# Linear attention with each head's scores and state products on its own rows of the array, and the output product of the last unit behind them

## The chip, the core and the metric

The kernel runs on one core of a Trainium2 chip. The time is the device time of one execution in microseconds (us). A core has TensorE (PE in the profile; its weight loads are PEld), VectorE (DVE), ScalarE (ACT), GpSimd (POOL) and DMA queues issued by SyncE (SP). Each engine runs its own instructions in order and waits on semaphores for the others. PSUM has eight banks, each with 512 f32 columns in 128 partitions.

## What is computed

One transformer block over x of 32 x 256 x 128: an adaptive layer norm, a gated linear attention, and a feed-forward part with its own attention and four experts. The change touches the gated linear attention alone. It has 4 heads with 32 key and 64 value features, in chunks of 64 positions:

```python
def step(Hst, inp):
    qi, ki, vi, bi = inp
    qg = qi * jnp.exp(bi) * scale
    kg = ki * jnp.exp(-bi)
    o_inter = jnp.einsum('bhcd,bhde->bhce', qg, Hst)
    A = jnp.einsum('bhtd,bhsd->bhts', qg, kg) * causal
    o_intra = jnp.einsum('bhts,bhse->bhte', A, vi)
    b_last = bi[:, :, -1:, :]
    kH = ki * jnp.exp(b_last - bi)
    H_new = jnp.exp(b_last).transpose(0, 1, 3, 2) * Hst + jnp.einsum('bhcd,bhce->bhde', kH, vi)
    return (H_new, o_inter + o_intra)
...
rms = jnp.sqrt(jnp.mean(o * o, axis=-1, keepdims=True) + EPS)
o_n = o / rms * g_norm_w
g = (x @ Wg).reshape(B, L, H, dv)
o = o_n * g * jax.nn.sigmoid(g)
return o.reshape(B, L, H * dv) @ Wo
```

## The kernel before

`linear_attention` goes over 16 units of two batches (512 positions, four tiles of 128). The engines' programs are written out by hand; each unit is one call of `body(u)` on each engine, the middle ones in a loop, and semaphores with a count per unit link them. A unit overlaps the next one and the last one: its body holds steps of units u-1, u, u+1 and u+2.

On TensorE a unit is: queries and keys (L544, L546), values and gate (L550, into banks 4 to 7), transposes of the next unit's normed rows (L511), the next unit's forget gate z (L518, bank 1), transposes of kH (L558), the scores (L564), the chunks' state products U (L575, 24 small ones on tiles of 64 rows and 32 columns), transposes of the last unit's output (L526), scores times values (L584), the last unit's output product y (L538, bank 1), and the states' part (L593), which adds to the same banks 4 and 5 and ends the unit's o.

The features of all heads lie side by side in the 128 partitions of qg and kg, 32 to a head. A product over all 128 rows would mix the heads. So VectorE makes `qg_bd` (L425), four copies of qg with the other heads' rows set to zero, and one score product takes 128 rows and 512 columns (4 heads of 128 positions) for each tile. In the same way `state_bd` (L459) holds each state four times with the other heads' rows at zero.

On VectorE the body is: qg, kg, kH (L412 to L420), qg_bd (L425), sg (L429, needs ScalarE's tanh tg), the next unit's g_m (L379), the last unit's normed output og2 (L396), the four masks att (L437), the statistics of unit u+2 (L362, L367), the state recurrence (L447, L452), state_bd, the gate's sums g_g and g_cum (L385, L389), xn of unit u+2 (L373), the last unit's gated output yg (L403, needs y), og (L472) and the sums of squares ss (L475). ScalarE does eb and enb (L292), hT (L275), v_sb (L307), tg (L309), kHt (L311), the gate's logarithms (L282 to L286), oT (L298) and sq (L319, needs o). GpSimd takes the inverse roots and adds yg to x. The values and gate product L550 of the next unit waits for og, since both use banks 4 to 7.

In the profile's names og2 is printed as og, and numbers at a name's end are left out.

Of the kernel before, what the change touches and what calls it, by code (L numbers as in the profile page):

```python
# [24 lines left out]
GH, GK, GV, CH = 4, 32, 64, 64  # L25
DV = GH * GV
UB = 2
# [23 lines left out]
def shape_constants():  # L51

    half = MD // 2
    pos = np.arange(T, dtype=np.float32)
    freq = (np.float32(1.0) / np.float32(10000.0) ** (np.arange(half, dtype=np.float32) / np.float32(half))).astype(np.float32)
    ang = (pos[None, :] * freq[:, None]).astype(np.float32)
    cos, sin = np.cos(ang).astype(np.float32), np.sin(ang).astype(np.float32)
    rope_cos = np.repeat(np.concatenate([cos, cos]), MH, axis=0)
    rope_sin = np.repeat(np.concatenate([-sin, sin]), MH, axis=0)
    ident = np.eye(P, dtype=np.float32)  # L60
    s, t = np.arange(P)[:, None], np.arange(P)[None, :]
    chunk_causal = ((s <= t) & (s // CH == t // CH)).astype(np.float32)
    above = np.where(t > s, -1e30, 0.0).astype(np.float32)
    scan_keep = np.tile((np.arange(UN) % CH != 0).astype(np.float32), (P, 1))
    head_of_row = (np.arange(P)[:, None] // GK == np.arange(GH)[None, :]).astype(np.float32)
# [6 lines left out]
    return {"rope_cos": rope_cos, "rope_sin": rope_sin, "ident": ident, "chunk_causal": chunk_causal,  # L72
            "above": above, "scan_keep": scan_keep, "head_of_row": head_of_row, "first_of_four": first_of_four,
            "before": before, "region0": region0, "multiples": multiples, "tile_no": tile_no}


def linear_attention(nc, a, x_res, ident, mhalf, rowmod_dram, consts_in, later):
# [3 lines left out]
    with ExitStack() as ctx:  # L81
        def sb(name, shape, dt=F32):
            return ctx.enter_context(nc.sbuf_tensor(name, shape, dt))

        def sem(name):
# [4 lines left out]
        head_of_row = sb("head_of_row_sb", [P, GH])  # L90
# [40 lines left out]
        qg_bd = sb("qg_bd", [P, UT, GH, P])  # L131
        att = sb("att", [P, UT, GH, P])
        state = sb("state", [P, UB, NCH - 1, GV])
        state_bd = sb("state_bd", [P, UB * (NCH - 1), GH, GV])
# [27 lines left out]
            "kH_ready", "qbd_ready", "kHT_ready", "kHt_ready", "A_ready", "att_ready", "U_ready", "H_step", "H_ready", "bd_ready",  # L162
            "o_ready", "sq_ready", "og_ready", "ss_ready", "ss_eps", "rrms_ready", "og2_ready", "oTp_ready",
            "oT_ready", "y_ready", "yg_ready", "x1_ready")}
        PER = {"ln1_stats": UT, "ln1_mean": UT, "xn_ready": UT, "hT_ready": UB, "vg_ready": UT, "A_ready": UT,
               "att_ready": UT, "qbd_ready": GH, "H_step": 3}
# [9 lines left out]
        def apart(eng):  # L176


            eng.sem_inc(own_step, 1)

        block = ctx.enter_context(nc.Block())

        CONST_LOADS = [
            (ident, "ident"), (chunk_causal, "chunk_causal"), (scan_keep, "scan_keep"), (head_of_row, "head_of_row"),
# [80 lines left out]
        def _(act):  # L265
# [35 lines left out]
            def body(u, first=False, last=False):  # L301
# [17 lines left out]
                act.activation(sq[:, :, :], PS[:, 4:6, :].rearrange("p k (h v) -> p (k h) v", v=GV), ACT.Square)\  # L319
# [13 lines left out]
        def _(dve):  # L333
# [73 lines left out]
            def body(u, first=False, last=False, ends=False):  # L407
# [14 lines left out]
                wait(dve, "qg_ready", u)  # L422
                wait(dve, "A_ready", u - 1)
                for h in range(GH):
                    dve.tensor_scalar(qg_bd[:, :, h, :], qg[:, :].rearrange("p (j t) -> p j t", j=UT),  # L425
                                      head_of_row[:, h:h + 1], None, ALU.mult).then_inc(S["qbd_ready"], 1)
# [3 lines left out]
                                         op0=ALU.add, op1=ALU.mult).then_inc(S["sg_ready"], 1)  # L430
                if not last:
                    gate_min(u + 1)
                if not first:
                    normed_output(u - 1)
                for j in range(UT):
                    wait(dve, "A_ready", u, j + 1)
                    dve.tensor_tensor(att[:, j, :, :], PS[:, 4 + j, :].rearrange("p (h t) -> p h t", h=GH),  # L437
                                      chunk_causal[:, :].unsqueeze(1).broadcast_to([P, GH, P]), ALU.mult)\
                       .then_inc(S["att_ready"], 1)
# [8 lines left out]
                for c in (1, 2):  # L448
                    wait(dve, "H_step", u, 1 if c == 1 else 2)
                    for i in range(UB):  # L450
# [5 lines left out]
                        if i == UB - 1:  # L456
# [4 lines left out]
                                  .broadcast_to([P, UB * (NCH - 1), GH, GV]),  # L461
                                  head_of_row[:, :].unsqueeze(1).unsqueeze(3)
                                  .broadcast_to([P, UB * (NCH - 1), GH, GV]), ALU.mult).then_inc(S["bd_ready"], 1)
# [4 lines left out]
                if not first:  # L468
# [3 lines left out]
                dve.tensor_tensor(og[:, :, :], PS[:, 4:6, :].rearrange("p k (h v) -> p (k h) v", v=GV),  # L472
                                  sg[:, :, :].rearrange("p j (h v) -> p (j h) v", v=GV), ALU.mult).then_inc(S["og_ready"], 1)
# [21 lines left out]
        def _(pe):  # L495
# [46 lines left out]
            def body(u, first=False, last=False):  # L542
# [9 lines left out]
                if not last:  # L552
                    normed_T(u + 1)
                    gate_z(u + 1)
# [27 lines left out]
                for j in range(UT):  # L582
                    for h in range(GH):
                        pe.matmul(PS[:, 4 + j // 2, (j % 2) * DV + h * GV:(j % 2) * DV + (h + 1) * GV],  # L584
                                  att[:, j, h, :], v_sb[:, j, h * GV:(h + 1) * GV],
                                  start=(j % 2 == 0 and h == 0), stop=False, skip_group_check=True)
                if not first:
                    output(u - 1, last)
                wait(pe, "bd_ready", u)
                for i in range(UB):  # L590
                    for c in range(1, NCH):
                        j, half = i * TB + c // 2, c % 2
                        mm = pe.matmul(PS[half * CH:(half + 1) * CH, 4 + j // 2, (j % 2) * DV:(j % 2 + 1) * DV],  # L593
                                       qg[:, i * T + c * CH:i * T + (c + 1) * CH], state_bd[:, i * (NCH - 1) + c - 1, :, :],
                                       start=False, stop=True, skip_group_check=True)
                mm.then_inc(S["o_ready"], 1)

# [1201 lines left out]
```

## Time and profile before

| | us |
|---|---|
| median of 3 runs | 1374.25 (1372.28 to 1376.09) |
| profiled execution | 1373.22 |
| span of the profiled execution, first to last instruction | 1371.0 |

| engine | busy us | share of the span |
|---|---|---|
| TensorE | 1076.1 | 78% |
| TensorE weight loads | 770.8 | 56% |
| VectorE | 969.5 | 71% |
| ScalarE | 642.8 | 47% |
| GpSimd | 658.1 | 48% |

The linear attention lies in the first 440 us or so, the feed-forward part behind it. A span is read from the first instruction's start to the last one's end; the profiled execution took 2.2 us more than its span. Shares of the whole span mix the two parts, so the reading goes by stretches of the attention alone.

### The profile page before, as it was taken

To read this page: it belongs to the slowest core of one execution; us is meant where nothing else is said; L and a number is where in the kernel's file an instruction comes from. 1 tells how busy PE (TensorE), PEld (TensorE's weight loads), DVE (VectorE), ACT (ScalarE), POOL (GpSimd) and SP (SyncE) were. 2 spreads that over 40 slices of the span, in tenths; PEclk is the share of its full clock that TensorE was granted. 3 is DMA by queue.
4 is the path that set the end of the run, shared out by engine and by line. 5 is a ranking of instruction groups with operands and counts; after the bars stand their busy time and mean duration, and the time that the engine had idled before them with its cause. 6 is when DMAs were issued, how large, how long until landed. Compare 5 with 4: busy or idle time off the path is not lost.

```text
span 1371.0 us, 34018 instructions
## 1 busy us (share of the span) xinstructions
PE 1076.1 (78%) x9664; PEld 770.8 (56%) x9664; DVE 969.5 (71%) x2464; ACT 642.8 (47%) x1553; POOL 658.1 (48%) x1056
## 2 busy tenths in 40 slices
PE   3778888888875378888888888888888873999950
PEld 1456455454644246565566656666566552999950
DVE  2858788777874478887887877887887733555547
ACT  2433444545341236566565656656556551444420
POOL 0522222122222547677677777777676553344420
PEclk9889999999997589999999999999999995999985
DMA  7100000000000354434434434434443401221138
GB/s 215 37 5 5 8 4 8 4 8 4 4 8 4 74 113 105 94 90 101 93 91 95 102 85 92 104 89 92 99 96 87 82 11 30 56 57 54 57 89 245
DMA packets 112770, 92.43 MB, mean 67 GB/s; under 512 B 12739, under 2 KB 104547, under 8 KB 109318
## 3 DMA queue, kind: packets, MB, share of 16 engines
q1 hardware_dynamic: 108358, 82.75, 25.6%
q0 software_dynamic: 4352, 8.96, 2.0%
q8 instruction: 28, 0.46, 0.1%
q14 instruction: 32, 0.26, 0.1%
HBM read 51.44 MB, written 39.44 MB: 66 GB/s over the span
## 4 chain that ended last, share of the span: by engine, by line
PE 18%; issue 14%; POOL 12%; DVE 8%; DMA 7%; ACT 6%; SPq 1%; POOLq 1%; ACTq 1%; DVEq 0%
PE PS L1745 5%; PE PS L1732 5%; ACT pexp L1138 4%; DMA qs<-negmax_dram 3%; POOL rt L1058 3%; POOL rows_dram L1105 2%; POOL pexp L1036 2%; PE PS L1742 1%; DVE nm L1278 1%; ACT parts L1150 1%; PE PS L1534 1%; DMA rt<-rowmod_dram 1%; DMA o_sb<-y_dram 1%; PE PS L1557 1%; PE PS L1521 1%
## 5 line engine op out<-in xcount | busy, mean ns | idle before, releaser
L1278 DVE TENSOR_REDUCE nm<-PS 128x2 f32<-128x512 f32 (+1 forms) x384 | 255.6, 684 | 76.5 <-PE PS L1574 43.4
L1138 ACT ACTIVATE pexp<-PS 128x512 f32<-128x512 f32 x384 | 214.0, 592 | 115.5 <-PE PS L1534 71.6
L1036 POOL TENSOR_SCALAR_AFFINE_SELECT pexp<-pexp 128x512 f32<-128x512 f32 x256 | 164.0, 641 | 111.3 <-ACT pexp L1138 110.4
L1121 POOL DMA_INDIRECT y_dram<-rt,to x68 | 66.7, 980 | 103.4 <-ACT rt L1237 80.5
L1557 PE MATMUL PS<-pexp,v 128*32 128x256 f32 (+1 forms) x2048 | 110.4, 333 | 1.3 <-ACT o_sb L1144 0.9
L1582 PE MATMUL PS<-ks,qs 128*128 128x256 bf16 x512 | 99.4, 277 | 0.0
L1534 PE MATMUL PS<-qs,ks 128*128 128x256 bf16 x512 | 83.0, 278 | 12.3 <-DMA qs<-negmax_dram 11.0
L1577 PE MATMUL PS<-above_sb,ident_b 128*128 128x256 bf16 x256 | 71.7, 280 | 23.8 <-DVE nm L1278 20.7
L221 POOL TENSOR_SCALAR ln_ve<-ln_mv 128x4 f32<-128x4 f32 x16 | 3.7, 230 | 168.5 <-DVE ln_mv L367 168.5
L564 PE MATMUL PS<-qg_bd,kg 128*128 128x512 f32 x128 | 59.1, 604 | 26.9 <-DVE sg L429 25.1
L1557 PEld LDWEIGHTS PS<-pexp,v 128*32 128x32 f32 x2048 | 53.8, 109 | 45.3 <-issue 19.2
L1745 PE MATMUL PS<-pexp 128*128 128x128 f32 x544 | 76.7, 285 | 0.0
L1105 POOL DMA_INDIRECT rows_dram<-a,row_at x64 | 65.0, 1015 | 23.1 <-issue 19.8
L1732 PE MATMUL PS<-o_sb,pexp 128*128 128x128 f32 x544 | 75.2, 281 | 0.0
L237 POOL TENSOR_TENSOR x_res<-x_res,yg 128x512 f32 (+1 forms) x16 | 20.3, 1266 | 108.8 <-DVE yg L403 108.8
L1150 ACT ACTIVATE parts<-rt 128x256 bf16<-128x256 f32 x64 | 26.7, 416 | 97.6 <-POOL rt L1058 97.5
L1242 ACT ACTIVATE pexp<-PS 128x512 f32<-128x512 f32 x68 | 40.6, 597 | 59.6 <-PE PS L1745 45.3
L550 PE MATMUL PS<-wvg,hT 128*128 128x512 f32 x128 | 60.8, 619 | 9.7 <-DVE og L472 9.7
L1475 DVE COPY pexp<-w 128x512 f32 x68 | 32.7, 481 | 49.8 <-PE PS L1745 34.2
L1745 PEld LDWEIGHTS PS<-pexp 128*128 128x128 f32 x544 | 67.3, 195 | 0.0
L1732 PEld LDWEIGHTS PS<-o_sb,pexp 128*128 128x128 f32 x544 | 66.1, 192 | 0.4
L319 ACT ACTIVATE sq<-PS 128x1024 f32<-128x1024 f32 x16 | 16.4, 1025 | 103.9 <-PE PS L593 103.9
(235 smaller groups left out, 2901.4 us busy)
## 6 DMA issues: line engine op xcount, KB each, us to landing
parts_dram<-parts SPq DMA_DIRECT2D x64, 192.0 KB, 2.1
qs<-parts_dram SPq DMA_DIRECT2D x32, 384.0 KB
ks<-parts_dram SPq DMA_DIRECT2D x32, 384.0 KB
parts_dram<-parts SPq DMA_DIRECT2D x64, 128.0 KB, 1.8
pexp<-rows_dram SPq DMA_DIRECT2D x68, 64.5 KB, 1.8
mod_bc<-rowmod_dram SPq DMA_DIRECT2D x32, 128.0 KB
parts_dram<-parts SPq DMA_DIRECT2D x64, 64.0 KB, 1.5
o_sb<-y_dram SPq DMA_DIRECT2D x16, 256.0 KB, 3.8
```

The source lines that it names most:

```text
L550: pe.matmul(PS[:, 4 + j, :], hT[:, j * P:(j + 1) * P], wvg[:, :], start=True, stop=True)\
L1036: pool.affine_select(out=buf, in_=buf, compare_op=ALU.is_ge, fill=0.0, base=0, pattern=[[0, 4], [1, P]], channel_multiplier=-1).then_inc(S ...
L1105: pool.indirect_dma_start(rows_dram[:, :], bass.IndirectOffsetOnAxis(row_at[:, t:t + 1], 0), a2[s.par][:, t, :], None).then_inc(rows_out, 16)
L1121: pool.indirect_dma_start(y_dram[:, :], bass.IndirectOffsetOnAxis(to[n.c % 4][:, 0:1], 0), ys[n.c % 4][:, :], None).then_inc(y_out[n.c % 4 ...
L1138: act.activation(pexp[:, hg % 2, x * 512:(x + 1) * 512], PS[:, PB[g % 2], :], ACT.Exp, scale=float(MD) ** -0.5).then_inc(S["prob_ready"], 1)
L1278: dve.tensor_reduce(to, PS[:, XB[g % 2], :].rearrange("p (h k) -> p h k", h=heads), AX.X, ALU.max, negate=True)\
L1534: mm = pe.matmul(bank[:, c * T:(c + 1) * T], k[:, 4 * hg + 2 * x + c, 0:P], q[:, 4 * hg + 2 * x + c, :], start=True, stop=True)
L1557: mm = pe.matmul(PS[32 * c:32 * c + 32, OB, o], v1[s.par][:, kt, rd, e, c, :], pexp[:, hg % 2, pr], start=(kt == 0 and e == 0), stop=(kt = ...
L1577: pe.matmul(bank.rearrange("p (h k) -> p h k", h=2)[:, :, P:2 * P], ident_b[:, :], above[:, :].unsqueeze(1).broadcast_to([P, 2, P]), start ...
L1582: mm = pe.matmul(bank[:, c * T:(c + 1) * T], q[:, h, P:2 * P], k[:, h, :], start=False, stop=True, skip_group_check=True)
L1732: mm = pe.matmul(bank, hidT[n.par][:, m, :], w2_now[n.par][:, m, :], start=False, stop=(m == HT - 1))
L1745: mm = pe.matmul(PS[:, HB[n.par], m * P:(m + 1) * P], w1_now[n.par][:, m * P:(m + 1) * P], xsT[n.par][:, :], start=False, stop=True, skip_ ...
```

## The change

- The scores: `qg_bd` is gone. Each head multiplies its own 32 rows of kg and qg, 128 columns at a time, 16 products in place of 4; head h writes bank 4+h. The tiles of one head thus lie side by side in one bank.
- The masks come one for each head, straight behind sg on VectorE, ahead of g_m and og2. They wait for all scores.
- Scores times values go head by head, each head behind its own mask, ahead of the last unit's output transposes. They write o with heads 0 and 1 in bank 4 and heads 2 and 3 in bank 5; sq and og read it in that order.
- `state_bd` holds each state twice instead of four times, and the states' part multiplies 64 rows (two heads) and 128 columns at a time, 12 products in place of 6, the two row halves into two banks.
- The transposes of kH go ahead of the next unit's gate product z.
- The last unit's output product goes behind the states' part.

```diff
@@ VectorE
-                wait(dve, "qg_ready", u)
-                wait(dve, "A_ready", u - 1)
-                for h in range(GH):
-                    dve.tensor_scalar(qg_bd[:, :, h, :], qg[:, :].rearrange("p (j t) -> p j t", j=UT),
-                                      head_of_row[:, h:h + 1], None, ALU.mult).then_inc(S["qbd_ready"], 1)
...
+                wait(dve, "A_ready", u)
+                for h in range(GH):
+                    dve.tensor_tensor(att[:, :, h, :], PS[:, 4 + h, :].rearrange("p (j t) -> p j t", j=UT),
+                                      chunk_causal[:, :].unsqueeze(1).broadcast_to([P, UT, P]), ALU.mult)\
+                       .then_inc(S["att_ready"], 1)
                 if not last:
                     gate_min(u + 1)
                 if not first:
                     normed_output(u - 1)
-                for j in range(UT):
-                    wait(dve, "A_ready", u, j + 1)
-                    dve.tensor_tensor(att[:, j, :, :], PS[:, 4 + j, :].rearrange("p (h t) -> p h t", h=GH),
...
-                                  .broadcast_to([P, UB * (NCH - 1), GH, GV]),
-                                  head_of_row[:, :].unsqueeze(1).unsqueeze(3)
+                                  .broadcast_to([P, UB * (NCH - 1), 2, GV]),
+                                  second_of_two[:, :].unsqueeze(1).unsqueeze(3)
...
-                dve.tensor_tensor(og[:, :, :], PS[:, 4:6, :].rearrange("p k (h v) -> p (k h) v", v=GV),
-                                  sg[:, :, :].rearrange("p j (h v) -> p (j h) v", v=GV), ALU.mult).then_inc(S["og_ready"], 1)
+                dve.tensor_tensor(pairs_of_heads(og), PS[:, 4:6, :].rearrange("p k (j e) -> p k j e", j=UT),
+                                  sg[:, :, :].rearrange("p j (k e) -> p k j e", k=2), ALU.mult).then_inc(S["og_ready"], 1)
@@ TensorE
                     normed_T(u + 1)
-                    gate_z(u + 1)
                 wait(pe, "kH_ready", u)
                 wait(pe, "qg_ready", u)
                 for j in range(UT):
                     mm = pe.transpose(PS[:, 2, j * P:(j + 1) * P], kH[:, j * P:(j + 1) * P], ident[:, :])
                 mm.then_inc(S["kHT_ready"], 1)
+                if not last:
+                    gate_z(u + 1)
                 wait(pe, "v_ready", u)
                 wait(pe, "sg_ready", u)
-                wait(pe, "qbd_ready", u)
                 for j in range(UT):
-                    pe.matmul(PS[:, 4 + j, :], kg[:, j * P:(j + 1) * P], qg_bd[:, j, :, :].rearrange("p h t -> p (h t)"),
-                              start=True, stop=True).then_inc(S["A_ready"], 1)
+                    for h in range(GH):
+                        mm = pe.matmul(PS[:, 4 + h, j * P:(j + 1) * P], kg[h * GK:(h + 1) * GK, j * P:(j + 1) * P],
+                                       qg[h * GK:(h + 1) * GK, j * P:(j + 1) * P], start=True, stop=True,
+                                       skip_group_check=True)
+                mm.then_inc(S["A_ready"], 1)
...
-                wait(pe, "att_ready", u)
+                for h in range(GH):
+                    wait(pe, "att_ready", u, h + 1)
+                    for j in range(UT):
+                        pe.matmul(PS[:, 4 + h // 2, (2 * j + h % 2) * GV:(2 * j + h % 2 + 1) * GV],
+                                  att[:, j, h, :], v_sb[:, j, h * GV:(h + 1) * GV],
...
                 if not first:
                     output_T(u - 1)
...
-                if not first:
-                    output(u - 1, last)
                 wait(pe, "bd_ready", u)
+                apart(pe)
...
+                        for k in range(2):
+                            rows = slice(2 * k * GK, 2 * (k + 1) * GK)
+                            mm = pe.matmul(PS[half * CH:(half + 1) * CH, 4 + k, j * 2 * GV:(j + 1) * 2 * GV],
+                                           qg[rows, i * T + c * CH:i * T + (c + 1) * CH],
+                                           state_bd[rows, i * (NCH - 1) + c - 1, :, :],
+                                           start=False, stop=True, skip_group_check=True)
                 mm.then_inc(S["o_ready"], 1)
+                if not first:
+                    output(u - 1, last)
```

TensorE in the loop of the steady units, from the scores to the unit's end, before:

```order
L575 MATMUL PS<-v_sb,kHt 32x64 [waits kHt_ready]
L575 MATMUL PS<-v_sb,kHt 32x64 x23
L526 MATMUL PS<-ident_sb,og 128x128 [waits oT_ready,og2_ready,att_ready]
L526 MATMUL PS<-ident_sb,og 128x128 x7
L584 MATMUL PS<-v_sb,att 128x64 x16
L174 REGISTER_ALU [waits yg_ready,oT_ready]
L538 MATMUL PS<-wo,oT 128x128 [waits g_min]
L538 MATMUL PS<-wo,oT 128x128 x7
L593 MATMUL PS<-state_bd,qg 64x256 [waits bd_ready]
L593 MATMUL PS<-state_bd,qg 64x256 x5
```

The same place after the change, from the third head's values on (L583; before them stand L563 scores, L576 state products and the first two heads' values; L524 output transposes, L595 states' part, L536 output product):

```order
L583 MATMUL PS<-v_sb,att 128x64 [waits att_ready]
L583 MATMUL PS<-v_sb,att 128x64 x3
L173 REGISTER_ALU
L583 MATMUL PS<-v_sb,att 128x64 [waits att_ready]
L583 MATMUL PS<-v_sb,att 128x64 x3
L524 MATMUL PS<-ident_sb,og 128x128 [waits oT_ready,og2_ready]
L524 MATMUL PS<-ident_sb,og 128x128 x7
L595 MATMUL PS<-state_bd,qg 64x128 [waits bd_ready]
L595 MATMUL PS<-state_bd,qg 64x128 x11
L173 REGISTER_ALU [waits yg_ready,oT_ready]
L536 MATMUL PS<-wo,oT 128x128 [waits g_min]
L536 MATMUL PS<-wo,oT 128x128 x7
```

The output product stood between the values and the states' part and now stands last; the values stand in four groups, each behind a mask, ahead of the output transposes.

VectorE in the second unit, from kH to the state recurrence, before:

```order
L420 TENSOR_TENSOR kH<-kg,eb 128x512 [waits kHT_ready,kg_ready]
L425 TENSOR_SCALAR qg_bd<-qg,head_of_row_sb 128x4x128 [waits A_ready,qg_ready]
L425 TENSOR_SCALAR qg_bd<-qg,head_of_row_sb 128x4x128 x3
L429 SCALAR_TENSOR_TENSOR sg<-tg,PS 128x1024 [waits og_ready,tanh_ready]
L379 TENSOR_SCALAR g_m<-PS,gk_b 128x512 [waits g_abs]
L396 TENSOR_TENSOR og<-og,rrms 128x1024 [waits og_ready,rrms_ready]
L437 TENSOR_TENSOR att<-PS,chunk_causal_sb 128x512 [waits A_ready] x4
L362 BN_STATS ln_st<-x_res 128x6 [waits xn_ready]
```

And after (L427 sg, L431 masks, L457 state_bd):

```order
L423 TENSOR_TENSOR kH<-kg,eb 128x512 [waits kHT_ready,kg_ready]
L427 SCALAR_TENSOR_TENSOR sg<-tg,PS 128x1024 [waits og_ready,tanh_ready]
L431 TENSOR_TENSOR att<-PS,chunk_causal_sb 128x4x128 [waits A_ready]
L431 TENSOR_TENSOR att<-PS,chunk_causal_sb 128x4x128 x3
L382 TENSOR_SCALAR g_m<-PS,gk_b 128x512 [waits g_abs]
L399 TENSOR_TENSOR og<-og,rrms 128x1024 [waits og_ready,rrms_ready]
L365 BN_STATS ln_st<-x_res 128x6 [waits xn_ready]
L365 BN_STATS ln_st<-x_res 128x6 x3
```

The four qg_bd rows are gone, and the four masks moved ahead of g_m and of the last unit's normed output, both of which are now queued behind the wait for the scores.

## Rows read from the trace of the kernel before

**Rows 1.** The page of the profile: the span.
```profile
span 1371.0 us, 34018 instructions
```

**Rows 2.** Busy time by stretch, two units; columns: length, engines' busy time, granted clock, DMA.
```profile
126.90:150.80 23.90, 20.26 (x147) 12.75 (x146) 18.95 (x38) 10.94 (x15) 5.72 (x5) 1.00 0.02 5
...
365.90:389.80 23.90, 20.29 (x147) 12.75 (x146) 18.95 (x38) 10.94 (x15) 5.80 (x5) 1.00 0.02 5
```

**Rows 3.** Timeline, one steady unit: start, length, engine, line, operation [idle before <-releaser].
```profile
206.28 2.00 PE L538 MATMUL PS<-wo,oT 128*128 128x128 f32 x16
...
208.22 1.94 PE L593 MATMUL PS<-state_bd,qg 128*64 128x256 f32 x12
208.78 0.68 DVE L403 TENSOR_TENSOR yg<-PS,ga_bc 128x512 f32<-128x512 f32 x1
...
211.05 1.02 PE L546 MATMUL PS<-hT,wk 128*128 128x512 f32 x2
...
211.25 1.23 DVE L472 TENSOR_TENSOR og<-PS,sg 128x1024 f32<-128x1024 f32 x1 [1.80 <-ACT sq L319]
...
212.53 3.70 PE L550 MATMUL PS<-wvg,hT 128*128 128x512 f32 x8 [0.46 <-DVE og L472]
...
217.99 1.12 PE L518 MATMUL PS<-hT,w 128*128 128x512 f32 x2 [1.31 <-ACT hT L275]
...
218.95 0.60 PE L558 MATMUL PS<-ident_sb,kH 128*128 128x128 f32 x4
...
219.79 1.22 DVE L429 SCALAR_TENSOR_TENSOR sg<-tg,PS 128x1024 f32<-128x1024 f32 x1 [2.69 <-ACT tg L309]
...
220.93 0.75 DVE L379 TENSOR_SCALAR g_m<-PS,gk_b 128x512 f32<-128x512 f32 x1
...
221.25 3.69 PE L564 MATMUL PS<-qg_bd,kg 128*128 128x512 f32 x8 [1.71 <-DVE sg L429]
...
221.59 1.22 DVE L396 TENSOR_TENSOR og<-og,rrms 128x1024 f32<-128x1024 f32 x1
...
225.60 0.86 DVE L362 BATCH_NORM_STATS2 ln_st<-x_res 128x6 f32 x4
...
225.73 1.09 PE L526 MATMUL PS<-ident_sb,og 128*128 128x128 f32 x8
...
226.66 3.68 PE L584 MATMUL PS<-v_sb,att 128*128 128x64 f32 x32
...
228.13 1.76 DVE L459 TENSOR_TENSOR state_bd<-state,head_of_row_sb 128x1536 f32<-128x1536 f32 x1
229.81 0.69 DVE L385 TENSOR_TENSOR g_g<-g_m,g_l 128x512 f32<-128x512 f32 x1
```

**Rows 4.** Timeline of TensorE in the first unit.
```profile
44.59 0.72 PE L575 MATMUL PS<-v_sb,kHt 64*32 64x64 f32 x48
45.45 3.79 PE L584 MATMUL PS<-v_sb,att 128*128 128x64 f32 x32
```

**Rows 5.** The line of the state products: duration ns min/median/max, first and last start.
```profile
L575 PE MATMUL PS<-v_sb,kHt x768: 212/216/241, 44.6 to 414.9; 64*32 64x64 f32 x192
```

**Rows 6.** Busy time by stretch, columns as in rows 2.
```profile
54.00:58.00 4.00, 1.38 (x3) 0.68 (x4) 4.00 (x5) 1.00 (x2) 3.94 (x2) 1.00 0.00 0
...
217.20:221.20 4.00, 1.56 (x6) 0.80 (x6) 1.41 (x2) 3.97 (x7) 0.00 (x0) 1.00 0.00 0
...
736.70:740.70 4.00, 2.26 (x30) 1.38 (x29) 3.97 (x13) 1.29 (x5) 2.65 (x5) 1.00 0.17 41
```

**Rows 7.** Timeline of the third unit, TensorE at half clock from 75.1.
```profile
73.98 2.48 DVE L437 TENSOR_TENSOR att<-PS,chunk_causal_sb 128x512 f32<-128x512 f32 x4
...
76.52 1.97 PE L526 MATMUL PS<-ident_sb,og 128*128 128x128 f32 x8 [5.50 <-DVE att L437]
...
78.28 6.93 PE L584 MATMUL PS<-v_sb,att 128*128 128x64 f32 x32
...
85.00 3.73 PE L538 MATMUL PS<-wo,oT 128*128 128x128 f32 x16
```

More of the change, by code:

```diff
@@ L72, in shape_constants @@
     return {"rope_cos": rope_cos, "rope_sin": rope_sin, "ident": ident, "chunk_causal": chunk_causal,
-            "above": above, "scan_keep": scan_keep, "head_of_row": head_of_row, "first_of_four": first_of_four,
+            "above": above, "scan_keep": scan_keep, "second_of_two": second_of_two, "first_of_four": first_of_four,
             "before": before, "region0": region0, "multiples": multiples, "tile_no": tile_no}
@@ L89, in linear_attention @@
         scan_keep = sb("scan_keep_sb", [P, UN])
-        head_of_row = sb("head_of_row_sb", [P, GH])
+        second_of_two = sb("second_of_two_sb", [P, 2])
         wq = sb("wq", [D, P])
@@ L130, in linear_attention @@
         sg = sb("sg", [P, UT, DV])
-        qg_bd = sb("qg_bd", [P, UT, GH, P])
         att = sb("att", [P, UT, GH, P])
         state = sb("state", [P, UB, NCH - 1, GV])
-        state_bd = sb("state_bd", [P, UB * (NCH - 1), GH, GV])
+        state_bd = sb("state_bd", [P, UB * (NCH - 1), 2, GV])
         sq = sb("sq", [P, UT * GH, GV])
@@ L161, in linear_attention @@
             "q_ready", "k_ready", "vg_ready", "v_ready", "tanh_ready", "sg_ready", "qg_ready", "kg_ready",
[L162 removed]
+            "kH_ready", "kHT_ready", "kHt_ready", "A_ready", "att_ready", "U_ready", "H_step", "H_ready", "bd_ready",
             "o_ready", "sq_ready", "og_ready", "ss_ready", "ss_eps", "rrms_ready", "og2_ready", "oTp_ready",
             "oT_ready", "y_ready", "yg_ready", "x1_ready")}
[L165 to L166 removed]
+        PER = {"ln1_stats": UT, "ln1_mean": UT, "xn_ready": UT, "hT_ready": UB, "vg_ready": UT, "att_ready": GH,
+               "H_step": 3}
         def wait(eng, name, n, k=None):
@@ L179, in apart, with pairs_of_heads @@
             eng.sem_inc(own_step, 1)
+        def pairs_of_heads(x):
+            return x[:, :, :].rearrange("p (j k h) v -> p k j (h v)", j=UT, k=2)
         block = ctx.enter_context(nc.Block())
         CONST_LOADS = [
-            (ident, "ident"), (chunk_causal, "chunk_causal"), (scan_keep, "scan_keep"), (head_of_row, "head_of_row"),
+            (ident, "ident"), (chunk_causal, "chunk_causal"), (scan_keep, "scan_keep"), (second_of_two, "second_of_two"),
             (wq, "wq"), (wk, "wk"), (wvg, "wvg"), (w1t, "w1t"), (w2, "w2"), (gk_b, "gk_b"), (gnorm, "gnorm"),
@@ L578, in body @@
                 mm.then_inc(S["U_ready"], 1)
-                wait(pe, "att_ready", u)
+                for h in range(GH):
[3 more added lines that the diff above has]
+                                  att[:, j, h, :], v_sb[:, j, h * GV:(h + 1) * GV],
+                                  start=(j == 0 and h % 2 == 0), stop=False, skip_group_check=True)
                 if not first:
                     output_T(u - 1)
[L582 to L586, printed above, removed]
-                if not first:
-                    output(u - 1, last)
                 wait(pe, "bd_ready", u)
+                apart(pe)
                 for i in range(UB):
@@ L592, in body @@
                         j, half = i * TB + c // 2, c % 2
-                        mm = pe.matmul(PS[half * CH:(half + 1) * CH, 4 + j // 2, (j % 2) * DV:(j % 2 + 1) * DV],
-                                       qg[:, i * T + c * CH:i * T + (c + 1) * CH], state_bd[:, i * (NCH - 1) + c - 1, :, :],
-                                       start=False, stop=True, skip_group_check=True)
+                        for k in range(2):
[4 more added lines that the diff above has]
+                                           start=False, stop=True, skip_group_check=True)
                 mm.then_inc(S["o_ready"], 1)
+                if not first:
+                    output(u - 1, last)
             pe.wait_ge(setup_v, 10)
```

8 lines of the change are left out of this document (3 added, 5 removed).

## Prediction, made before the changed kernel was run

> **What bounds the kernel now.** I read the page's span [rows 1], then busy time by stretch, then one unit's timeline. The change touches only the linear attention, which runs 16 units of two batches; each steady one lasts 23.90 us, with TensorE at its full clock of 2.4 GHz [rows 2]. In the timeline [rows 3] one follows which operation starts as soon as another ends. From the value and gate product (L550, 212.53) the way goes over transposes, ScalarE's hT, v_sb and tg and VectorE's sg (ends 221.01) to the scores (L564, 221.25): 8.72 us, with TensorE idle for part of it. From there TensorE itself is the way: scores 3.7, state products (L575), transposes (L526) from 225.73, values (L584) 3.68, output projection (L538) 1.94, state part (L593) 1.94. Then sq on ScalarE and og on VectorE (211.25 to 212.48) release the next L550. VectorE is close behind: it ends state_bd at 229.89, TensorE asks for it at 232.1. So a saving on TensorE of more than about 2.2 us between scores and L593 meets VectorE's chain.
>
> **What the change does to a unit, at full clock.**
> The four masked copies qg_bd go. They stood in VectorE's wait for tg, before sg at 219.79 [rows 3], so this gives nothing. The gate product (L518) moves behind the kH transposes (L558). Before, z ran from 217.99 and the transposes after it; now the transposes run straight behind the xn transposes, and z still waits for hT and ends at about 219.1. Neither is late for the scores; 8.72 us stay. The constant load is smaller by two columns, nothing.
>
> Scores: 4 products of 512 columns over 128 rows become 16 of 128 columns over 32 rows, the heads on different rows and in different banks. Columns are as many (2048); if the four heads run at once, only a quarter of the time is spent. The nearest rows are the state products, 24 on tiles of 64x32 with 64 columns, two instructions each [rows 5]. They start at 44.59, and a product on the whole array starts behind them at 45.45 [rows 4]. An f32 instruction takes 0.43 us for 512 columns (3.7 us over 8 [rows 3]), so 48 of 64 columns one after another would be 2.6 us. They took 0.86, so different rows and columns really ran at once. For the scores this gives 3.43/4 = 0.86 us and about 0.3 for the last to land: **1.2 us**. Bounds: 1.0 (no tail beyond what the next product shows) and 3.9 (weight loads of 128 columns one behind the other, 32 at the 0.115 us of L584). The Trainium skill, TensorE: Matmul & The Clock Gate, section "Part 3: Packing small matmuls", has four row tiles at 3.07 times the speed; as an estimate from that page alone the scores would take 3.69/3.07 = 1.20 us. No run here shows 32-row tiles yet.
>
> Masks: before they went on between the score products; now VectorE waits for all scores, then does four masks, which took 2.48 us in a row at 73.98 [rows 7], and only then g_m (0.66 to the next start), og2 (1.14: its 1.22 less the 0.08 by which VectorE's operations overlap, as g_m's 0.75 stands to 0.66), the statistics and state steps (225.60 to 228.13, 2.53), and state_bd. That one is halved: between 0.69 for 512 (g_g) and 1.22 for 1024 elements, 0.95 for 768, where 1.76 stood. From the end of the scores: 0.05+2.48+0.66+1.14+2.53+0.95 = **7.8 us** until L595 may start. TensorE alone has, behind the first mask, 0.75 + 3.68 (values) + 1.09 (transposes) = 5.5, so it now idles 2.2 us there. The per-head waits of the values cost nothing: a head's values take 0.92, its mask 0.62.
>
> State part: the same 1536 columns in 12 products on 64x64 tiles, two row halves in two banks. Bounds 0.9 (all pairs at once) and 1.94 (as L593); I take **1.0** as the row halves overlapped in [rows 4].
>
> Output behind it: before it was hidden from og but lay ahead of L593. Now y(u-1) comes after L595, and VectorE has yg(u-1) queued ahead of og(u), which everything waits for. So from L595's end: 2.0 (L536) + 0.05 + 0.69 (yg) + 1.23 (og) + 0.05 = **4.0 us**, where 2.4 stood (210.16 to 212.53), though the 1.94 ahead of L593 is gone. VectorE's own g_g to yg (229.81 to 208.78 a unit later, 2.87) hides beneath L595 and L536. The query and key products used to fill the wait for sq and og (L546 ends at 212.07); behind L536 they end at about 12.65 us from the scores' end, og at 12.8. ScalarE's sq lay within the 1.1 us from L593's end to og, so it is done before yg is.
>
> Sum: 8.72 + 1.2 + 7.8 + 1.0 + 4.0 = **22.7 us**, 1.2 less than 23.90. Over the 15 periods 18 us: the profiled 1373.2 (1371.0 and 2.2 around it) would become **1355**.
>
> **The clock.** This sum holds only while TensorE's clock stays full. The rows [rows 6] show stretches ahead of falls to 1.2 GHz: 54 to 58 us with 1.38 us busy of 4.0, fallen at its end; 736.7 to 740.7 with 2.26 busy, fallen at its end. The steady unit's thinnest, 217.2 to 221.2, has 1.56 busy and held every time. It is thus near the edge. In the changed unit the kH transposes leave this stretch and only z is left, 1.1 of 4.0 us, thinner than one that fell; what follows are scores that stream for 0.9 us instead of 3.4, and then comes the second idle stretch, 2.2 us ahead of L595. I found no stretch of the running kernel with so little work that kept its clock. The skill's TensorE: Matmul & The Clock Gate, section "Why this matters for your kernels", warns of longer idle gaps than any of these; by it the clock stays up and the time is that of the first rival. The row at 740.7, where two idle gaps of under 1 us stand ahead of a fall, speaks against it.
>
> What a fall costs stands in [rows 7]: the transposes 1.97 for 1.09, the values 6.93 for 3.68, the output 3.73 for 2.00; and the values at half clock did not bring it back, only the output product did, at 88.7. (1) Falls in the wait ahead of the scores, back in the output product: scores +1.0; TensorE's chain to L595 is 1.4+6.9+2.0 = 10.3 instead of the 7.8 it had under VectorE, +2.5; L595 +0.9; output +0.9. Together +5.3: 28.0 us. (2) Falls ahead of L595: +0.9, output +1.7: 25.3. (3) No fall: 22.7. Each fall moves where the next thin stretch stands, so I expect a mixture, not one of them in all units, and take a third each: 25.3, say **25.2 us**, 1.3 more than before. 15 x 1.3 = 19.5, from 1373.2 to 1392.7; the median stands 1 us above the profiled execution, the first unit, where no output moves, gains 1 to 2 us. I forecast **1392**. Bounds: mostly (2) and (3), 24.0, gives 1375; mostly (1), 27, gives 1420.
>
> **The rivals.**
> *The clock holds*: then 22.7 a unit and 1355, faster. For it: the present unit holds at 1.56 of 4.0, and no rule for the fall can be read off one number. Against: [rows 6]. It decides the sign: with falls in fewer than about one unit in four the gain outweighs them. Chance 0.15.
> *Falls and gain cancel*: 23.8 to 24.1 a unit, 1370 to 1378. Chance 0.08.
> *The score tiles don't overlap* (weight loads in a row): scores 3.9, unit 25.4 at full clock, 1396; with falls beyond 1420. Speaks against it that in [rows 4] the loads of 48 small weights overlapped too. Chance 0.07.
> The forecast's own case keeps 0.70.
>
> **How the numbers follow.** A measurement tells 0.3%, 4.1 us, from no change. Slower: 0.70 plus the tiles' 0.07, less 0.06 for the low edge of my own range: 0.71. Faster: 0.15 plus a little of the low edge: 0.18. Same: 0.11. The range goes to 1355, so that the clock that holds is at its edge, and up to 1420; left out are the tiles' case and the far end of half-clock units. Where the clock falls alone, it is 1375 to 1420.
>
> **What would show it.** Steps of the sum: the score line (L563) 1.2 us a unit from first start to last end; L595 about 1.0; VectorE's first mask right behind the scores; yg ending just before og starts, og ahead of L548. Clock: granted clock well under 1.00 between 100 and 400 us (1.00 before), values (L583) in some units near 7 us in place of 3.7, unit periods that differ, instead of 23.90 each. If the clock reads 1.00 throughout and units last 22.7, the forecast was wrong in the clock and right in the sum; if L563 takes over 2 us, in the tiles. The feed-forward part after 427 us should be the same but for where its own few clock falls land, a few microseconds either way.

## The result

| | before | changed |
|---|---|---|
| median, us | 1374.25 (7 runs) | 1383.96 (7 runs, 1382.32 to 1393.06) |
| ratio | 1 | 1.0071 (1.0045 to 1.0097) |
| span of the profiled execution | 1371.0 | 1382.9 |
| scores, us a unit | 3.69 [rows 3] | 1.17 and 1.71 in turn |
| period of a steady unit | 23.90 [rows 2] | 24.9 and 26.35 in turn |
| granted clock, 100 to 400 us | 1.00 | 0.77 |

The changed kernel is slower by 0.7%, in the direction and the range forecast, 8 us under the forecast time. The granted clock in tenths, in 40 slices of the span, on the two pages (before, then changed) shows where: in the changed kernel full clock was lost again and again all through the attention, slices 2 to 13.

```profile
PEclk9889999999997589999999999999999995999985
...
PEclk9777867878778579999999999999999995999985
```

Busy time by stretch in the changed kernel (columns as in [rows 2]): the attention's middle; half clock in one unit; full clock from there to the next unit's scores; the last 4 us of that, ahead of the fall; and half clock again, in two pieces.

```profile
100.00:400.00 300.00, 262.52 (x2085) 199.69 (x2085) 190.76 (x385) 127.66 (x164) 67.77 (x60) 0.77 0.02 5
...
249.20:259.30 10.10, 10.07 (x82) 9.50 (x74) 9.96 (x26) 1.47 (x3) 1.26 (x2) 0.50 0.00 0
259.40:273.00 13.60, 10.38 (x66) 5.90 (x64) 6.07 (x8) 8.29 (x13) 4.39 (x3) 1.00 0.03 10
...
269.00:273.00 4.00, 1.58 (x18) 0.79 (x22) 1.22 (x1) 3.95 (x7) 0.00 (x0) 1.00 0.00 0
273.00:283.20 10.20, 10.20 (x113) 9.80 (x107) 8.76 (x22) 1.80 (x2) 1.26 (x2) 0.50 0.00 0
283.20:286.60 3.40, 3.40 (x31) 2.74 (x30) 1.60 (x5) 1.69 (x2) 0.00 (x0) 0.50 0.00 0
```

Ahead of 273 us TensorE was busy for 1.58 of 4.0 us, with z and the first of the scores; before, 1.56 us held [rows 6]. Busy time alone does not sort these two stretches; the changed one has the 32-row tiles in it. Nor does it sort this one, of the kernel before in its last unit, which has an idle gap of 2.89 us ahead of the scores at 410.79 and kept full clock:

```profile
407.00:411.00 4.00, 1.11 (x7) 0.61 (x6) 2.87 (x6) 2.43 (x3) 1.39 (x1) 1.00 0.00 0
```

From 273.0 to 286.6 the clock is 1.2 GHz, although TensorE is never idle there.

The timeline of two units (start, length, engine, line, operation [idle before <-releaser]), beside [rows 3]:

```profile
237.77 1.22 DVE L470 TENSOR_TENSOR og<-PS,sg 128x1024 f32<-128x1024 f32 x1
...
244.49 1.12 PE L516 MATMUL PS<-hT,w 128*128 128x512 f32 x2 [0.88 <-ACT hT L278]
...
247.67 1.17 PE L563 MATMUL PS<-qg,kg 32*128 32x128 f32 x32 [2.05 <-DVE sg L427]
...
248.90 2.48 DVE L431 TENSOR_TENSOR att<-PS,chunk_causal_sb 128x512 f32<-128x512 f32 x4 [1.38 <-PE PS L563]
...
249.64 7.09 PE L583 MATMUL PS<-v_sb,att 128*128 128x64 f32 x32
...
255.58 0.96 DVE L457 TENSOR_TENSOR state_bd<-state,second_of_two_sb 128x768 f32<-128x768 f32 x1
...
256.52 1.91 PE L524 MATMUL PS<-ident_sb,og 128*128 128x128 f32 x8
...
258.37 1.55 PE L595 MATMUL PS<-state_bd,qg 64*64 64x128 f32 x24
...
259.85 2.05 PE L536 MATMUL PS<-wo,oT 128*128 128x128 f32 x16
...
262.65 1.21 DVE L470 TENSOR_TENSOR og<-PS,sg 128x1024 f32<-128x1024 f32 x1
...
272.54 1.71 PE L563 MATMUL PS<-qg,kg 32*128 32x128 f32 x32 [2.05 <-DVE sg L427]
...
275.19 7.09 PE L583 MATMUL PS<-v_sb,att 128*128 128x64 f32 x32
...
283.91 1.97 PE L595 MATMUL PS<-state_bd,qg 64*64 64x128 f32 x24
...
285.82 2.44 PE L536 MATMUL PS<-wo,oT 128*128 128x128 f32 x16
...
289.00 1.22 DVE L470 TENSOR_TENSOR og<-PS,sg 128x1024 f32<-128x1024 f32 x1
```

The scores in the first of them run at full clock: 1.17 us (L563 at 247.67). The masks follow as one block of 2.48 at 248.90, state_bd is ready at 256.54. But the clock fell at 249.1, and the values (L583) take 7.09 us where L584 took 3.68; the output transposes start at 256.52, when by the sum they should long be done. TensorE, not VectorE, is now late at the states' part, which starts at 258.37, 9.5 us behind the scores' end and not 7.8. The clock is back at 259.35. The next unit's clock falls at 273.0, already in its scores (1.71 us), and is back at 286.6, 0.8 us into its output product; the states' part takes 1.97 us in place of about 1.1: 26.35 us (262.65 to 289.00). The unit before took 24.88 (237.77 to 262.65). All units from 135 to 416 us alternate like this.

The span's 11.9 us are these. From the second unit's og to the fifteenth's, 13 periods, 310.8 us before and 333.4 now: +22.7. From the first og to the second 36.37 before and 27.67 now: -8.7. From the fifteenth to the last 22.18 and 19.27: -2.9. The first og comes 0.3 earlier, and what follows the last og takes 1.1 more. So a steady unit lost more by the clock than the new order gave it, and a gain at the start, of which the prediction had only a part, took back more than a third of the 22.7.

### The profile page after: what moved, and what is told of

It is laid out like the page before. It is cut to its first block, busy times and chain, and to the rows that moved or that the text cites. A ratio compares the mean times of both kernels' runs of the same rounds, so it can differ in the third digit from the quotient of the medians.

```text
span 1382.9 us, 35109 instructions
## 1 busy us (share of the span) xinstructions
PE 1095.3 (79%) x10240; PEld 825.4 (60%) x10240; DVE 925.0 (67%) x2400; ACT 642.8 (46%) x1553; POOL 654.9 (47%) x1056
## 4 chain that ended last, share of the span: by engine, by line
PE 17%; issue 13%; POOL 12%; DMA 8%; DVE 7%; ACT 6%; SPq 1%; POOLq 1%; DVEq 1%; ACTq 1%
PE PS L1750 4%; PE PS L1737 4%; ACT pexp L1143 4%; DMA qs<-negmax_dram 3%; POOL rt L1063 2%; POOL rows_dram L1110 2%; POOL pexp L1041 2%; DVE nm L1283 1%; PE PS L1747 1%; DMA o_sb<-y_dram 1%; PE PS L1539 1%; ACT parts L1155 1%; DMA negmax_dram<-nT 1%; PE PS L1562 1%; PE PS L1526 1%
## 5 line engine op out<-in xcount | busy, mean ns | idle before, releaser
L583 PE MATMUL PS<-v_sb,att 128*128 128x64 f32 x512 | 103.7, 396 | 0.5 <-DVE att L431 0.2
L583 PEld LDWEIGHTS PS<-v_sb,att 128*128 128x128 f32 x512 | 100.8, 306 | 3.6 <-DVE att L431 3.6
L1539 PE MATMUL PS<-qs,ks 128*128 128x256 bf16 x512 | 82.9, 277 | 11.9 <-DMA qs<-negmax_dram 11.0
L301 ACT ACTIVATE oT<-PS 128x1024 f32<-128x1024 f32 x16 | 16.4, 1023 | 142.3 <-PE PS L524 142.3
L1539 PEld LDWEIGHTS PS<-qs,ks 128*128 128x128 bf16 x512 | 40.4, 98 | 43.2 <-issue 18.8
```

The costliest lines, as they stand in the source:

```text
L583: pe.matmul(PS[:, 4 + h // 2, (2 * j + h % 2) * GV:(2 * j + h % 2 + 1) * GV], att[:, j, h, :], v_sb[:, j, h * GV:(h + 1) * GV], start=(j = ...
L1539: mm = pe.matmul(bank[:, c * T:(c + 1) * T], k[:, 4 * hg + 2 * x + c, 0:P], q[:, 4 * hg + 2 * x + c, :], start=True, stop=True)
```

## Experiments

Each ran beside runs of the kernel before on the same chip; ratios are to it, with 95% intervals. They test one theory, that the new order is faster at full clock and loses it through idle TensorE, against the rival that VectorE's longer chain (all masks behind all scores, yg ahead of og) is what costs. "Filling" means extra products into a bank that nobody reads at the time:

```diff
+            def filler(bank, n=2):
+                for _ in range(n):
+                    pe.matmul(PS[:, bank, :], w12[:, :], hT[:, :], start=True, stop=True)
```

### 1. Both idle stretches filled

```diff
                     gate_z(u + 1)
+                    filler(0)
...
                     output_T(u - 1)
+                if not last:
+                    filler(2)
                 wait(pe, "bd_ready", u)
```

> The changed kernel with idle stretches of TensorE filled: two products of 512 columns (1.7 us at full clock), whose results nobody reads, behind z ahead of the scores, and two behind the output transposes ahead of the states' part. Clock theory: the clock stays at 1.00 in the attention, a unit takes the 22.7 us of the sum at full clock (the changed kernel's periods are 24.9 and 26.35 in turn, 25.6 on average), 14 periods x 3.0 = 42 us less than 1384: about 1342. Rival (VectorE's longer chain and the output behind the states' part make it slow): work only added to TensorE, nothing taken from VectorE, so 1384 or more.

1346.59 us, ratio 0.9817 (0.9788 to 0.9847). More work, all of it useless, made the changed kernel 37 us faster. By stretch, and one unit's timeline (L552 is the values and gate product, L542 the filling, L568 the scores, L602 the states' part, L536 the last unit's output):

```profile
100.00:400.00 300.00, 264.43 (x2498) 175.26 (x2497) 213.69 (x414) 139.47 (x178) 74.34 (x65) 1.00 0.02 6
```

```profile
242.88 3.70 PE L552 MATMUL PS<-wvg,hT 128*128 128x512 f32 x8 [0.29 <-DVE og L470]
...
249.29 1.88 PE L542 MATMUL PS<-hT,w 128*128 128x512 f32 x4
...
251.51 1.17 PE L568 MATMUL PS<-qg,kg 32*128 32x128 f32 x32 [0.33 <-DVE sg L427]
...
258.00 1.88 PE L542 MATMUL PS<-hT,w 128*128 128x512 f32 x4
...
260.51 1.09 PE L602 MATMUL PS<-state_bd,qg 64*64 64x128 f32 x24 [0.64 <-DVE state_bd L457]
...
261.54 2.05 PE L536 MATMUL PS<-wo,oT 128*128 128x128 f32 x16
...
263.72 0.69 DVE L406 TENSOR_TENSOR yg<-PS,ga_bc 128x512 f32<-128x512 f32 x1 [0.48 <-PE PS L536]
```

The clock is 1.00. The sum can be read off term by term: the values and gate product at 242.88 to the scores at 251.51 is 8.63 (8.72 in the sum); scores 1.17 (1.2); from their end at 252.68 to the states' part at 260.51 7.83 (7.8); the states' part to the output 1.03 (1.0); the output's start to yg 2.18. All steady periods are 22.72, where 22.7 was worked out. The rival falls with this run: nothing was taken from VectorE.

### 2 and 3. Only one stretch filled

The first edit of experiment 1 alone, and the second alone.

> Only the two products ahead of the scores. Clock theory: the fall ahead of the scores, which is what every unit of the changed kernel shows, is gone; one may come ahead of the states' part instead and costs less (the states' part and the output at half clock). Units near 24.1, about 1363. If the only thin stretch were the one ahead of the scores: 1342 as with both. Rival: 1384.

> Only the two products ahead of the states' part. Clock theory: the clock falls ahead of the scores as before, TensorE is then late there and has no idle stretch to fill, so the two products cost up to 1.7 us more at half clock and full clock comes back with them: units of 26 to 27.5, 1395 to 1410, slower than the changed kernel. Rival (idle time ahead of the states' part as such is harmless and free): 1384, no difference.

Filling ahead of the scores: 1371.67, ratio 0.9983 (0.9966 to 0.9999), most periods 24.1 to 24.3, clock 0.92. That is 12 us under the changed kernel, 25 over both filled and 9 over what was expected: the clock now falls ahead of the states' part instead.

```profile
100.00:400.00 300.00, 251.54 (x2281) 177.00 (x2279) 202.14 (x404) 135.65 (x173) 68.95 (x61) 0.92 0.02 5
```

TensorE at the end of one unit (L600 states' part, L536 output), both at half clock behind a wait of 2.36 us (in a unit of 25.33 us; in one of 24.2 the output takes 2.64, as full clock comes back within it):

```profile
224.11 1.97 PE L600 MATMUL PS<-state_bd,qg 64*64 64x128 f32 x24 [2.36 <-DVE state_bd L457]
226.01 3.78 PE L536 MATMUL PS<-wo,oT 128*128 128x128 f32 x16
```

Filling ahead of the states' part alone: 1399.33, ratio 1.0157 (1.0098 to 1.0217), periods 28.1, 27.7 and 22.7 in turn. On TensorE (L542 filling, L601 states' part):

```profile
236.19 1.88 PE L542 MATMUL PS<-hT,w 128*128 128x512 f32 x4
238.72 1.09 PE L601 MATMUL PS<-state_bd,qg 64*64 64x128 f32 x24 [0.64 <-DVE state_bd L457]
...
264.04 2.83 PE L542 MATMUL PS<-hT,w 128*128 128x512 f32 x4
266.80 1.09 PE L601 MATMUL PS<-state_bd,qg 64*64 64x128 f32 x24
```

At 236.19 the filling ran in idle time at full clock, and VectorE was waited for still (the only kind of unit that takes 22.7). At 264.04 TensorE came late from the values at half clock, and the 2.83 us of filling stood in the way. So what helps at the one place costs at the same place when the clock is already down; the first loss, ahead of the scores, decides. Why one unit in three keeps its clock at the scores, behind the same z and the same idle gaps of 0.88 and 2.05 us, no run tells.

### 4. Output product ahead of the states' part, scores' stretch filled

```diff
+                if not first:
+                    output(u - 1, last)
                 wait(pe, "bd_ready", u)
...
                 mm.then_inc(S["o_ready"], 1)
-                if not first:
-                    output(u - 1, last)
```

> The two products ahead of the scores, and the last unit's output product moved ahead of the states' part again, where TensorE would idle. Clock theory: clock 1.00; the output fills the idle stretch from 5.6 us behind the scores, delays the states' part by about 1.0, and takes 2.6 us (output and yg) off the way from there to og, against which sq stands with 1.1: a unit 22.3 us, about 1338. Rival (VectorE's chain is the bound whatever the output does): as e1, no better.

1340.38, ratio 0.9775 (0.9739 to 0.9812), periods 22.15. The timeline at the unit's end:

```profile
256.85 0.96 DVE L457 TENSOR_TENSOR state_bd<-state,second_of_two_sb 128x768 f32<-128x768 f32 x1
...
256.86 2.05 PE L536 MATMUL PS<-wo,oT 128*128 128x128 f32 x16 [1.27 <-ACT oT L301]
...
258.83 1.09 PE L602 MATMUL PS<-state_bd,qg 64*64 64x128 f32 x24
...
260.59 0.68 DVE L406 TENSOR_TENSOR yg<-PS,ga_bc 128x512 f32<-128x512 f32 x1
...
261.19 1.21 DVE L470 TENSOR_TENSOR og<-PS,sg 128x1024 f32<-128x1024 f32 x1
```

The output (L536) runs while VectorE makes state_bd and delays the states' part: it starts 8.72 us behind the scores' end (250.11), against 7.83 in experiment 1; og starts 2.4 us behind it, right behind yg. At full clock the change's order of these two costs 0.57 us a unit.

### 5 and 6. In the kernel before: kH transposes ahead of z

```diff
                 if not last:
                     normed_T(u + 1)
-                    gate_z(u + 1)
...
                 mm.then_inc(S["kHT_ready"], 1)
+                if not last:
+                    gate_z(u + 1)
```

and the same with one filling product behind z.

> The kernel before with one edit: the kH transposes ahead of z, as in the changed kernel. At full clock nobody waits longer by it, since z still starts when hT is ready and the scores when sg is: the sum says 1374, no difference. Clock theory: what is left between 217.2 and 221.2 is z alone, 1.1 us of 4.0; the clock falls there, the scores (3.7) and what follows run at half clock for some us: units of 25 to 26 instead of 23.90, 1390 to 1400. If the order of these two does not matter to the clock: 1374 with the clock at 1.00.

> The same with one product of 512 columns (0.86 us), whose result nobody reads, behind z. Clock theory: the clock holds, units of 23.90, 1374 as the kernel before. If e5 is slow for a reason other than the clock, this is as slow as e5 or slower.

Moved: 1380.73, ratio 1.0044 (1.0023 to 1.0065). Moved and filled: 1373.18, ratio 0.9993 (0.9979 to 1.0006). An exchange that keeps nobody waiting costs 0.4%, and 0.86 us of useless work a unit takes it back. The size was missed: 6 us, not 15 to 25. The 12 runs lie in two groups, six from 1374.8 to 1378.6 and six from 1382.9 to 1387.2. The profiled one is of the first; there the clock fell once in the steady units, at the end of the first stretch below, and not again before 413 us:

```profile
98.90:102.90 4.00, 1.41 (x3) 0.59 (x4) 1.74 (x2) 3.95 (x7) 0.00 (x0) 1.00 0.01 2
...
130.00:400.00 270.00, 230.14 (x1699) 145.14 (x1698) 215.02 (x419) 121.66 (x156) 63.02 (x55) 1.00 0.02 5
```

In it the steady period is 23.89 with the one exception of 25.59. The granted clock over the whole run is 0.931 to 0.936 in the faster six and 0.926 to 0.931 in the slower six, which fits more falls in these; where they lie was not seen.

Two of its units on TensorE, the one with the fall and the next (L518 is z, L565 the scores):

```profile
102.62 5.39 PE L565 MATMUL PS<-qg_bd,kg 128*128 128x512 f32 x8 [2.14 <-DVE sg L429]
...
124.94 1.13 PE L518 MATMUL PS<-hT,w 128*128 128x512 f32 x2 [0.88 <-ACT hT L275]
...
128.21 3.69 PE L565 MATMUL PS<-qg_bd,kg 128*128 128x512 f32 x8 [2.14 <-DVE sg L429]
```

Ahead of these scores stands what stands ahead of them in the changed kernel: z alone, between idle gaps of 0.88 and 2.14 us. Yet the clock held in twelve such units in a row. So the thin stretch alone does not lose the clock. What differs is what follows it, 3.69 us of scores on the whole array against 1.17 us on 32-row tiles, but no run changed the scores alone, and in experiment 3 one unit in three held with the short ones.

### 7. The changed kernel with the kH transposes behind z

> The changed kernel with this part undone: the kH transposes behind z again. Clock theory: the stretch ahead of the scores has 1.5 to 1.7 us of work in 4.0 again, at the edge; falls there become rarer, and those ahead of the states' part stay possible: units between 22.7 and 25.2, on average 24, about 1360. Rival (the order does not matter): 1384.

1371.27, ratio 0.9962 (0.9945 to 0.9978), clock 0.92, periods 24.1 to 25.3. This one exchange is worth 13 us in the changed kernel. It comes out like experiment 2: 0.6 us of transposes in the right place do what 1.7 us of filling did there, and the falls ahead of the states' part remain. The time is 11 us over what was expected.

### 8 and 9. Output ahead, nothing filled

The edit of experiment 4 without filling; then with the kH transposes behind z too.

> The changed kernel with the last unit's output product ahead of the states' part again, nothing else (the fast version with filled stretches, without the filling). At full clock this is the better place: units of 22.15 were measured with the stretch ahead of the scores filled, 1340, against 22.72 with the output behind. Clock theory: the clock falls ahead of the scores again, and the longest dense run of TensorE (output, query and key, values and gate), which brought the clock back, is cut by the states' part, so it comes back later: units of 28 to 30, 1415 to 1445, slower than the changed kernel by more than any cost at full clock. Rival (the order of the output decides, the clock is secondary): 1384 less 8, 1376.

> The same with the kH transposes behind z as in the kernel before; no filling. Clock theory: falls in some units only, those at 28.9, the others at 22.2: on average 25 to 26, 1375 to 1390. If it came out at 1340 the filling would not be needed.

Output ahead alone: 1425.65, ratio 1.0364 (1.0332 to 1.0397), the slowest of all, with periods of 27.6, 28.8 and 28.9; with the transposes behind z as well: 1346.63, ratio 0.9808 (0.9779 to 0.9838), periods 22.15. By stretch, the one and the other:

```profile
100.00:400.00 300.00, 252.49 (x1887) 193.24 (x1885) 172.30 (x341) 113.98 (x146) 60.90 (x53) 0.72 0.02 5
```

```profile
100.00:400.00 300.00, 226.87 (x2408) 161.24 (x2408) 214.22 (x415) 139.71 (x179) 76.42 (x66) 0.99 0.02 6
```

The better order at full clock is the worst one at the clock that it gets, 85 us apart from the same order with two products filled in. In the second the falls that were expected in some units did not come; in the profiled run no steady unit has one. Its runs spread over 9 us: two at 1342.4 with a clock of 0.936 and 0.937 over the run, two at 1350.84 and 1351.69 with 0.926 and 0.929, so these may have had some.

### 10. The start: masks ahead of og2 in the second unit of the kernel before

```diff
-                if not first:
+                if not first and not late:
                     normed_output(u - 1)
                 for j in range(UT):
                     wait(dve, "A_ready", u, j + 1)
...
+                if late:
+                    normed_output(u - 1)
...
-            body(1)
+            body(1, late=True)
```

and on TensorE the values ahead of the output transposes in that unit.

> The kernel before, where in the second unit alone the masks go ahead of the last unit's normed output og2 and the values ahead of its transposes. There og2 waits until 72.8 for GpSimd, which is filling buffers for the later part, and masks and values are queued behind it: the period from the second og to the third is 36.4 us, 27.7 in the changed kernel. If that queueing is where the changed kernel gains at the start: 1366 to 1368, the period 28 to 30. If the gain came from the tiles or the smaller state_bd: 1374.

1363.00, ratio 0.9913 (0.9898 to 0.9929); the period from the first og to the second is 26.34 in place of 36.37 (the expectation calls it the second to the third). Both gains are larger than expected. In the kernel before GpSimd fills buffers for the later part until 69.4 and only then makes rrms, for which VectorE's og2 waits, with the masks behind it (73.98, [rows 7], which are of the second unit, not the third). GpSimd and VectorE of the kernel before:

```profile
58.94 5.71 POOL L254 MEMSET v<- 128x1024 f32 x15
...
69.19 0.20 POOL L254 MEMSET wuv<- 64x128 f32 x1
...
69.90 2.91 POOL L232 TENSOR_TENSOR rrms<-ss_e,mhalf 128x16 f32<-128x16 f32 x1
```

```profile
72.84 1.23 DVE L396 TENSOR_TENSOR og<-og,rrms 128x1024 f32<-128x1024 f32 x1 [5.59 <-POOL rrms L232]
```

The changed kernel has the masks at 66.92 and the values behind them, and only og2 waits:

```profile
66.92 2.48 DVE L431 TENSOR_TENSOR att<-PS,chunk_causal_sb 128x512 f32<-128x512 f32 x4 [2.29 <-PE PS L563]
...
67.80 3.96 PE L583 MATMUL PS<-v_sb,att 128*128 128x64 f32 x32
...
71.85 1.23 DVE L399 TENSOR_TENSOR og<-og,rrms 128x1024 f32<-128x1024 f32 x1 [1.78 <-POOL rrms L235]
```

So masks ahead of og2 are a gain of their own at the start, for a reason that has nothing to do with tiles; the changed kernel's first period is 8.7 us shorter. In experiment 10 that period shrinks by 10.0 us; the kernel before also ran at half clock behind its 5.5 idle us there ([rows 7]), and how much of the gain is the clock's was not told apart. VectorE there, masks first:

```profile
71.01 0.69 DVE L437 TENSOR_TENSOR att<-PS,chunk_causal_sb 128x512 f32<-128x512 f32 x1 [0.17 <-PE PS L566]
73.69 1.23 DVE L396 TENSOR_TENSOR og<-og,rrms 128x1024 f32<-128x1024 f32 x1 [1.99 <-POOL rrms L232]
```

### 11. The version that is best

The changed kernel, output ahead of the states' part, kH transposes behind z, one filling product ahead of the scores.

> The changed kernel with the output product ahead of the states' part and the kH transposes behind z, and one product of 512 columns (0.86 us), whose result nobody reads, ahead of the scores. Clock theory: as the version with two such products, units of 22.15 at a clock of 0.99 to 1.00, about 1340, and no slower runs in which the clock falls in some units, as the version without any had (1342 to 1352). If those runs were not slower by the clock, it is 1347 here too.

1338.37, ratio 0.9745 (0.9718 to 0.9773), 2.6% faster than the kernel before and 46 us faster than the changed one; steady periods 22.15, clock 0.99 between 100 and 400 us. Five of its six runs took 1337.1 to 1340.4 us; one took 1345.75, with a clock of 0.933 over the run against 0.941 to 0.944, so the expectation of no slower runs missed once.

## Why the prediction held, and where it did not

- **The sum at full clock** (22.7 us a unit) was right to 0.02 us, and its terms too: scores 1.17 for 1.2, the wait for state_bd 7.83 for 7.8, the states' part 1.03 for 1.0 (experiment 1). It took rows of 64x32 tiles for 32x128 ones; weight loads of different rows did overlap, as 32 of them went in with the scores' 1.17 us. (Its 0.43 us for an instruction of 512 columns is 3.43 over 8; 3.7 over 8 would be 0.46.) The Trainium skill, TensorE: Matmul & The Clock Gate, section "Part 3: Packing small matmuls", has four row tiles at 3.07 times the speed, on 512 columns each; here, on 128 columns, it was 3.69/1.17 = 3.15.
- **That the clock decides the sign** was right. The rival in which the clock holds is what experiment 1 makes of the kernel: 1347, where 1355 was worked out without the gain at the start. The Trainium skill, TensorE: Matmul & The Clock Gate, section "Why this matters for your kernels", warns of idle gaps longer than any here; the trace goes against taking shorter ones for safe, as the clock fell behind idle gaps of 0.88 and 2.05 us.
- **Its argument for the fall was weaker than it looked.** It found no stretch with as little work as 1.1 us in 4.0 that kept its clock. The kernel before has one in its last unit (1.11 us, 407 to 411, above), and experiment 5 has twelve more. That the clock fell in every steady unit of the changed kernel is measured; why it fell there and not in these stays open, so the right sign owes something to luck.
- **The step that failed is the mixture of cases.** Its thirds (falls ahead of the scores 28.0, ahead of the states' part 25.3, none 22.7) gave 25.3, taken as 25.2, and 25.65 was measured, but no such mixture: every steady unit fell at the scores, and none ahead of the states' part, since TensorE at half clock has no idle stretch there. The case ahead of the scores was sized at +5.3 and measured +2.2 and +3.65. It had the scores at 2.2, the states' part at 1.9 and the output at 2.9, all slowed; one kind of unit has 1.17, 1.55 and 2.05, the other 1.71, 1.97 and 2.44. From the scores' end to the states' part TensorE took 9.5 and 9.7 us, not 10.3, as the values started 0.8 to 0.9 us behind the scores and not 1.4. The clock fell up to 1.4 us behind the scores' start and was back in the states' part or 0.8 us into the output, where in [rows 7] it came back at the output's end. The values at 7.09 (6.9 forecast) and the transposes at 1.9 (2.0) came as priced. An error too high in the case and too low in how often it comes cancelled; the near hit at 25.65 is luck.
- **The first unit's gain** was put at 1 to 2 us. It is 8.7, at the second unit, and experiment 10 has masks that no longer queue behind og2 and GpSimd as a cause that is enough for it. The prediction had read only the steady units. It counted 1.3 us more for each of 15 periods: 13 of them came 5.8 us above that in all, the first 10.0 and the last 4.2 below it. Together this is about the 8 us by which 1392 was too high. Why the last period is shorter stays open.
- **The chain's other terms**: yg did end just ahead of og, L548 followed og, and the removed copies gave nothing, as said. The 1.9 us of query and key products hid, as said. The feed-forward part changed by 1 us.

## What to carry to other kernels

Where TensorE waits in every unit, a change that makes its work shorter can cost it the clock, and then what it runs takes up to twice as long (values 7.09 us for 3.68). Cost such a change at both clocks. Neither the busy time of the stretch ahead nor its idle gaps told here where the clock would fall, so test it: useless or merely well placed work in an idle stretch is a cheap test and a cheap remedy. In the best version most of the gain is order (1.9% without filling, experiment 9); 0.86 us of filling a unit brings it to 2.6%. Read the first units of a pipelined loop as well as the steady ones: what is queued behind a wait there may be the largest single item.

## What the runs showed of the hardware

- Products on tiles of 32 rows and 128 columns, in four banks, run side by side: 32 instructions in 1.17 us at full clock.
- In the changed kernel TensorE was busy without a break from 273.0 to 286.6 us, and the granted clock was 0.50 (1.2 GHz) all that while.
- The clock fell with 1.58 us busy of the last 4.0 (changed kernel, 273.0) and held with 1.11 (kernel before, 407 to 411).
- The order of two short operations that keep nobody waiting was worth 6 us in the kernel before, 13 us in the changed one, and 79 us with the output ahead (experiments 5, 7, and 8 against 9).
